# An attention stage's second norm set later in its slots, and its rows turned by DMA transposes instead of TensorE

**Profiler page.** The page is one execution under the profiler, slowest core; times in us unless marked ns, Lnnn a source line. Parts: engine busy times, 40 slices in busy tenths (PEclk is TensorE's granted clock), DMA queues, the critical chain, the costliest instruction groups (busy, mean ns, idle before and its releaser), DMA issues.

```text
span 2056.9 us, 25126 instructions; the slowest of 8 cores (2040.7 to 2056.9 us)
## 1 busy us (share of the span) xinstructions
PE 1873.8 (91%) x9504; PEld 875.5 (43%) x9504; DVE 736.5 (36%) x966; ACT 584.9 (28%) x856; POOL 186.6 (9%) x336
## 2 busy tenths in 40 slices
PE   0778787557999999999999999999999999999998
PEld 0433343223444444444444444444444444444443
DVE  1466555425656565530011000000100001169993
ACT  0344555524434343412021111202030302212220
POOL 4441122201010101000000000000000000000000
PEclk9999999778999999999999999999999999999999
DMA  9994122188599986333000001010100003267751
GB/s 173 179 175 114 42 81 80 65 151 220 147 195 204 192 187 163 123 144 123 16 26 11 31 6 36 6 36 1 41 1 16 26 16 128 103 178 252 237 172 62
DMA packets 74102, 213.86 MB, mean 104 GB/s; under 512 B 6145, under 2 KB 35201, under 8 KB 64386
## 3 DMA queue, kind: packets, MB, share of 16 engines
q1 hardware_dynamic: 53458, 145.12, 22.0%
q0 software_dynamic: 20528, 67.13, 18.5%
HBM read 194.42 MB, written 76.55 MB: 132 GB/s over the span
## 4 chain that ended last, share of the span: by engine, by line
PE 74%; DMA 3%; DVE 1%; issue 0%; ACT 0%; SPq 0%; DVEq 0%; POOL 0%; ACTq 0%; POOLq 0%
PE bank L1127 21%; PE bank L1148 21%; PE bank L1108 10%; PE bank L1085 10%; PE bank L1185 9%; DMA rm_rep<-slot_embeds 1%; PE bank L1097 1%; DMA xn_tm<-L_sp 1%; DVE m_run L1300 1%; DMA reg_h<-se_t 1%; ACT reg_h L1386 0%; SPq L1010 0%; PE bank L1166 0%; PE bank L1195 0%; DVE reg_a L1264 0%
## 5 line engine op out<-in xcount | busy, mean ns | idle before, releaser
L1417 ACT ACTIVATE reg_h<-bank 128x512 bf16<-128x512 f32 x256 | 153.0, 598 | 706.2 <-PE bank L1127 706.2
L1285 DVE TENSOR_TENSOR reg_e<-bank,gb_rep 128x512 bf16<-128x512 f32 x56 | 36.1, 686 | 690.3 <-PE bank L1148 690.3
L1085 PE MATMUL bank<-hx,reg_h 128*128 128x512 bf16 x1024 | 230.2, 384 | 35.6 <-DVE reg_h L1236 19.2
L1148 PE MATMUL bank<-xn_tm,reg_h 128*128 128x512 bf16 x1024 | 226.2, 379 | 0.0
L1148 PE MATMUL bank<-reg_a,reg_h 128*128 128x512 bf16 x1024 | 226.2, 379 | 0.0
L1108 PE MATMUL bank<-reg_a,xn_tm 128*128 128x512 bf16 x1024 | 225.7, 379 | 0.5 <-DVE reg_s L1274 0.5
L1127 PE MATMUL bank<-reg_s,reg_f 128*128 128x512 bf16 x1024 | 222.6, 379 | 0.2 <-DVE reg_s L1274 0.2
L1127 PE MATMUL bank<-reg_s,hx 128*128 128x512 bf16 x1024 | 222.5, 379 | 0.0
L1085 PEld LDWEIGHTS bank<-hx,reg_h 128*128 128x128 bf16 x1024 | 100.9, 99 | 158.8 <-issue 41.5
L1127 PEld LDWEIGHTS bank<-reg_s,hx 128*128 128x128 bf16 x1024 | 100.0, 98 | 121.3 <-issue 0.6
L1148 PEld LDWEIGHTS bank<-reg_a,reg_h 128*128 128x128 bf16 x1024 | 100.3, 98 | 120.7
(11 more groups left out here) (150 smaller groups left out, 1715.2 us busy)
## 6 DMA issues: line engine op xcount, KB each, us to landing
L_sp<-reg_h SPq DMA_DIRECT2D x32, 1024.0 KB, 7.3
xn_tm<-L_sp SPq DMA_DIRECT2D x20, 1024.0 KB, 12.5
rm_rep<-slot_embeds SPq DMA_DIRECT2D x32, 512.0 KB, 8.4
w_bf<-w POOLq DMA_DIRECT2D x12, 1024.0 KB, 12.2
x_b<-x SPq DMA_DIRECT2D x18, 512.0 KB, 4.1
xn_tm<-wmod POOLq DMA_DIRECT2D x32, 256.0 KB, 14.4
x_sp<-x_b SPq DMA_DIRECT2D x16, 512.0 KB, 3.3
reg_h<-se_t POOLq DMA_DIRECT2D x8, 1024.0 KB, 11.3
```

The source lines that it names most:

```text
L1085: mm = e.matmul(bank[nb][:, 0:512], se_g[(i // 4) % 2][:, c:c + 128], hx[:, j * HS + nb * 512:j * HS + (nb + 1) * 512], start=(j == 0), st ...
L1148: mm = e.matmul(bank[4 + 2 * (t % 2) + half][:, 0:512], reg_h[:, hc * 512 + st * 128:hc * 512 + (st + 1) * 128], w2_at(hc, half), start=(h ...
L1285: e.tensor_tensor(dst, bank[4 + 2 * (t % 2) + half][:, 0:512], gb_rep[:, half * 512:(half + 1) * 512], ALU.mult).then_inc(p_ev, 1)
L1417: e.activation(reg_h[:, hc * 512:(hc + 1) * 512], bank[u % 4][:, 0:512], AF.Gelu).then_inc(h_act, 1)
```

**Old kernel.**

- time, median of 3 runs: 2057.12 us (2049.03 to 2297.51)
- the profiled execution: its time, its span: 2058.43 us, 2056.9 us
- spans of the eight cores: 2040.7 to 2056.9 us
- busy: TensorE matmul, VectorE, ScalarE, GpSimd: 91%, 36%, 28%, 9%
- TensorE busy from 300 to 350 us, 350 to 400 us: 34.22 us, 37.03 us of 50
- granted clock from 300 to 350, 350 to 400, 400 to 450 us: 0.92, 0.81, 0.66
- plain loads of x from SP, 512 KB, issue to landing: 4.1 us

**Computes.**

```python
h = _layernorm(x) * (1 + ca) + sa
q, k, v = split(h @ w_qkv)                         # 8 heads of 128
q_phi = elu(q @ proj) + 1;  k_phi = elu(k @ proj) + 1
s = q_phi . k_phi in a window of 7;  attn = (s @ v) / (s.sum(-1) + 1e-8)
x = x + ga * (attn @ w_out + b_out)                # x2 in the kernel
h = _layernorm(x) * (1 + cb) + sb                  # second norm
xn = rms_norm(h, gamma_x);  se = rms_norm(slot_embeds, gamma_slot)
logits = einsum('bsd,etd->bset', xn, se)
...                                                # dispatch, experts, combine
x = x + gb * _L0_ffn_ref(h, ...)
```

**Patch.**

`second_norm` is split: the mean goes to the end of `add_x`, and the two passes run one slot later, between the two masks. `add_x` moves behind the first `attended`. On ScalarE both squares move behind both denominators, and the copies of the turned rows go. The transposes on TensorE go; SP issues a DMA transpose of each tile's rows from `xn_tm` into `hx`. GpSimd normalizes, and SP loads, one tile less far ahead. There is one slot more (27).

```diff
 SP
-                    for i in range(4, 9):
+                    for i in range(4, 8):
                         load_ln(i)
...
+                        t = op_tile(s - 2)
+                        if t is not None:
+                            e.wait_ge(xn_ok, t + 1)
+                            e.dma_start_transpose(
+                                hx[:].rearrange("p (j c) -> p j c", c=HS)
+                                [:, :, t * 128:(t + 1) * 128],
+                                xn_tm[:, t * D:(t + 1) * D]).then_inc(xt_in[t % 2], 16)
-                        if s + 9 < NT:
-                            load_ln(s + 9)
+                        if s + 8 < NT:
+                            load_ln(s + 8)
...
+                    for i in range(2):
+                        e.wait_ge(xt_in[i], 16 * 8)
 GpSimd
+                        if s + 6 < NT:
+                            normalize(s + 6)
                         if op_tile(s - 2) is not None:
                             row_norm(op_tile(s - 2))
-                        if s + 7 < NT:
-                            normalize(s + 7)
 TensorE
-                        if op_tile(s - 2) is not None:
-                            xn_transpose(op_tile(s - 2), s)
 VectorE
                         ev.then_inc(x2_ok, 1)
-
-                    def second_norm(i):
                         m = mean2[:, i:i + 1]
                         e.drain()
...
                         e.drain().then_inc(mean_ok, 1)
+
+                    def second_norm(i):
+                        m = mean2[:, i:i + 1]
...
                             masked(u, 0)
-                        if op_tile(s - 1) is not None:
-                            add_x(op_tile(s - 1))
+                        if op_tile(s - 2) is not None:
+                            second_norm(op_tile(s - 2))
                         if 0 <= u < UNITS:
                             masked(u, 1)
                         if 1 <= s < UNITS:
                             phi_q(s)
                         if 0 <= u < UNITS:
                             attended(u, 0)
+                        if op_tile(s - 1) is not None:
+                            add_x(op_tile(s - 1))
+                        if 1 <= s < UNITS:
+                            phi_k(s)
                         if s + 5 < NT:
                             ev_ln(s + 5)
-                        if 1 <= s < UNITS:
-                            phi_k(s)
                         if 0 <= u < UNITS:
                             attended(u, 1)
                         if s + 7 < NT:
                             stats(s + 7)
-                        if op_tile(s - 1) is not None:
-                            second_norm(op_tile(s - 1))
 ScalarE
+                        if 1 <= s < UNITS:
+                            exp_q(s)
+                        if 0 <= s - 1 < UNITS:
+                            denom(s - 1, 0)
+                        if 1 <= s < UNITS:
+                            exp_k(s)
+                        if 0 <= s - 1 < UNITS:
+                            denom(s - 1, 1)
                         if t2 is not None:
                             e.wait_ge(h2_ok, t2 + 1)
                             e.activation(xn_tm[:, t2 * D:(t2 + 1) * D], h2_b[:], AF.Square,
                                          accum_out=ssn[:, t2:t2 + 1]).then_inc(h2_sq, 1)
-                        if t3 is not None:
-                            e.wait_ge(xt_mm, t3 + 1)
-                            e.activation(hx[:].rearrange("p (j c) -> p j c", c=HS)
-                                         [:, :, t3 * 128:(t3 + 1) * 128],
-                                         t_bf.rearrange("p (j c) -> p j c", c=128), AF.Copy
-                                         ).then_inc(xt_ev, 1)
...
+                        if t1 is not None:
+                            e.wait_ge(x2_ok, t1 + 1)
+                            e.activation(sq_scr[:], x2_b[t1 % 3][:], AF.Square,
+                                         accum_out=ssq2[:, t1:t1 + 1]).then_inc(x2_sq, 1)
+                        if s + 4 < 17:
+                            ev_values(s + 4)
                         if t2 is not None:
                             e.wait_ge(nrm2_ok, t2 + 1)
                             e.activation(xn_tm[:, t2 * D:(t2 + 1) * D], h2_b[:], AF.Copy,
                                          scale=ssn[:, t2:t2 + 1]).then_inc(xn_ok, 1)
...
```

More of the change, by code:

```diff
@@ L38 @@
            17: 11, 18: 12, 19: 13, 21: 14, 22: 15}
-SLOTS = 26
+SLOTS = 27
 BF = ml_dtypes.bfloat16
@@ L220, in build @@
             xn_ok = sem("xn_ok")
-            xt_mm = sem("xt_mm")
-            xt_ev = sem("xt_ev")
+            xt_in = [sem("xt_in%d" % i) for i in range(2)]
             def op_tile(s):
                 return OP_SLOT.get(s)
-            def xt_before(s):
-                return sum(1 for k in OP_SLOT if k + 2 < s)
             def v_before(s):
@@ L356, in _ @@
                     load_pieces(w_out, dr["w_out"], 8, wout_in)
-                    normalize(6)
                     for s in range(SLOTS):
@@ L389, in mod_cols, with ln_transpose @@
                         mm.then_inc(mv_mm, 1)
-                    def ln_transpose(i, s):
+                    def ln_transpose(i):
                         e.wait_ge(ln_ok, i + 1)
@@ L394, in ln_transpose @@
                             e.wait_ge(lt_ev, i)
-                        if s is not None and xt_before(s) >= 1:
-                            e.wait_ge(xt_ev, xt_before(s))
                         for j in range(DJ):
@@ L538, in out_proj @@
                             mm.then_inc(op_mm, 1)
[L540 to L549, removed]
                     e.wait_ge(silu_ok, 1)
@@ L554, in _ @@
                     for i in range(4):
-                        ln_transpose(i, None)
+                        ln_transpose(i)
                     e.wait_ge(proj_in, 16)
@@ L562, in _ @@
                         values(t)
-                    ln_transpose(4, None)
+                    ln_transpose(4)
                     for s in range(SLOTS):
@@ L577, in _ @@
                         if s + 5 < NT:
-                            ln_transpose(s + 5, s)
+                            ln_transpose(s + 5)
                         if 0 <= u < UNITS:
@@ L806, in _ @@
                     for s in range(SLOTS):
-                        t1, t2, t3 = op_tile(s - 1), op_tile(s - 2), op_tile(s - 3)
+                        t1, t2 = op_tile(s - 1), op_tile(s - 2)
+                        if 1 <= s < UNITS:
[6 more added lines that the diff above has]
+                            denom(s - 1, 1)
                         if t2 is not None:
@@ L825, in _ @@
                                          scale=ssn[:, t2:t2 + 1]).then_inc(xn_ok, 1)
[L826 to L835, removed]
                         if s < 3:
```

**After the run.** Change in run time: -1.4%.

The changed kernel took 2021.78 us (median of 4 runs, the lowest 2019.41). Against the kernel before the ratio is 0.9855, with a 95% interval from 0.981 to 0.9899: 1.0 to 1.9% faster.

The account below looks back on a forecast made before the run. The prediction took a ring of TensorE, VectorE and ScalarE to bound the attention slots: of at most 59 us, 30 would be gained, less 3 to 8 at the end, net about 24, giving 2033 us, range 1998 to 2076.

Parts of the forecast that it names:

- a ring of ScalarE and VectorE with TensorE waiting in it: Attention stage, first 417 us: TensorE, VectorE and ScalarE hand work to each other each slot; no engine full while projections run.
- TensorE waits for the first mask behind the norm's passes (25.5 us): Attention slots: VectorE finishes the norm's second pass before masking; TensorE idles 2.13 us in the slot shown, 25.5 over the stage.
- for the weighted result behind ScalarE's square (23.5 us): Attention slots: the denominator sits behind ScalarE's square; TensorE idles 2.11 us in the slot shown, 23.5 over the stage.
- At most 59 us are to be had, about half will be: Attention stage: TensorE's waits of 25.5 and 23.5 us plus 10 us of transposes; about half expected as gain.
- The transposes are worth 10 us at most: TensorE in the attention stage: sixteen groups of transposes at 0.62 us each go, 10 us more to gain.
- ScalarE also loses its copies: ScalarE in the attention stage: its 1.02 us copies go; no gain was stated for them.
- its 30 us: Attention stage: gain left after the new delays, some 2 us for each of the slots with a projection.
- The added wait of the projection for the addition: Slots with a projection: x is added behind the first weighted result, so the projection starts to wait for its banks.
- the passes ahead of the second mask: VectorE in the attention slots: the norm's two passes now delay the second mask by 2.6 us.
- 3 to 8 us lost at the end: End of attention stage: an exposed 256 KB DMA turn of 5 to 10 us replaces 1.01 us transposes and 1.02 us copy.
- the net forecast was 24 us: Whole change: 30 us gained in the attention slots, 3 to 8 us lost at its end, net about 24 us.
- The way to a slower kernel: SP queue: a 20 us turn delays x's loads and stores; kernel near 2150 us; slower by over 2% given 0.20.

**Why the prediction was right about the direction and short in size.**

The main cause: in the attention stage most slots with a projection were set by a ring of ScalarE and VectorE with TensorE waiting in it, and the change took the turning and steps of the norm out of TensorE's way in that ring. The next block's products start at a mean of 430.6 us before and 399.5 after, 31.2 us earlier. From the queries of slot 8 to those of slot 19 it is 19.1 us less: TensorE idles 22.8 us instead of 31.5, 6.2 us of transposes are gone, and 4.2 us come from the same products run faster, at a granted clock of 0.96 against 0.91. With the turning moved to DMA alone, and VectorE's and ScalarE's old orders kept, the next block's products start at 413.0 us; with ScalarE's new order added at 406.1, with VectorE's added at 399.5. With both new orders and TensorE still turning it is 416.4. So the orders bring 14 us and the turning 17, whichever of the two comes first.

- *TensorE waits for the first mask behind the norm's passes (25.5 us) and for the weighted result behind ScalarE's square (23.5 us); the two count together.* The waits were there, adding them was wrong. The mask's fell to 6.2 us, the other stayed at 23.3. With the turning on DMA and ScalarE's new order in place they were 23.6 and 11.0 us; VectorE's new order then made them 6.2 and 23.3, and TensorE idled as much as without it (22.8 and 23.6 us from slot 8 to 19). The 6.6 us that it still brought went with TensorE's busy time, 3.7 us less there at a better clock; what moved the clock is open.
- *At most 59 us are to be had, about half will be, some 2 us in each slot with a projection.* The sum was near (24.1 us up to the start of slot 19's queries, 2.2 of them before the first slot, and 4.8 behind), the spread was not. Slots 10 to 13, three of which also form values, gained nothing: the forecast took no engine to be full while projections run, but TensorE was busy 13.4 of the 14.3 us of slot 10. Slots 8 and 9 gained 10.5 us, 4.6 of them in one wait of 6.99 us, where the old order put GpSimd's first-norm tile and the gate rows ahead of the mask as well; slots 14 to 18 gained 8.8.
- *The transposes are worth 10 us at most, on TensorE; ScalarE also loses its copies* (named, and given no time). This is the step that failed. The turning was worth 17 us and the orders 14, where the forecast drew most of its 30 us from the orders (49 of the 59 us are their two waits); that the sum came near is luck, one term too small and the other too large. With the turning on DMA alone the kernel went from 2055.1 to 2038.5 us. With a stand-in copy put back on ScalarE (of the same size, waiting for nothing, read by nobody) it took 2053.7 us, beside 2054.2 for the kernel before on that chip, although TensorE still turned nothing: the start of the next block's products gave back 14.5 of its 17.6 us. The stand-in held ScalarE 1.35 us and the true copy 0.90, so by an estimate (14.5 x 0.90 / 1.35) about 10 us were the copy's. The stand-in made slots 14, 15 and 16 longer by 1.1, 0.7 and 3.3 us, 1.4 of the last in slower products. Idle time was what misled: ScalarE was busy 28% of the span, yet in that ring a step of about 1 us on it made the slot longer.
- *The added wait of the projection for the addition.* Right and small: 5.4 us. The other cost that was expected, the passes ahead of the second mask, fits the rise of the wait for the weighted result from 11.0 to 23.3 us when VectorE's new order was added last; no run has the passes alone.
- *3 to 8 us lost at the end, a DMA's landing in place of transposes and a copy.* This term failed too: nothing was lost. The DMA transposes landed in 3.1 us, where 5 to 10 had been estimated from a 512 KB load of 4.1 us; from the last scaled rows to the next block it took 5.70 us with either. From slot 19's queries on the stage gained 4.8 us. The turning on DMA alone gained 4.0 of them (51.7 to 47.7 us), and the stand-in copy gave 3.1 of those back (50.8). This is most of why the net forecast was 24 us and the measured gain, 31.2 us to the start of the next block, higher.
- *The way to a slower kernel: a turn of 20 us holding up SP's queue.* It did not happen, at 1.24 us of issue on SP and 3.1 us to landing.

What the prediction did not see is how the parts hang together. VectorE's new order with ScalarE's old one, the turning on DMA, took 2074.07 us, 0.8% slower than before: the square at the head of ScalarE's slot then waits 7.44 us for a norm that has only begun. ScalarE's new order with VectorE's old one took 2031.74: the one buffer of h2 makes the norm wait 2.26 us for the scaled rows. And what the turning costs moves with the orders. In the new ones it is TensorE's transposes (2041.08 us with them): from slot 8 to 19 TensorE is busy 9.1 us more, 6.2 of them in transposes, while a stand-in copy on ScalarE leaves these slots as they are (2026.79 us, one run).

**What to carry to other kernels.**

Where engines wait for each other in turn, find the ring that sets the period and price every step in it, also on an engine that is mostly idle over the span; the same step elsewhere in that engine's order may cost nothing. Do not add up the waits that one engine shows on others in a ring: when one goes, another can take its place. Before a consumer is left early in one engine's program, check that its producer is not moved later in another's: half of such a pair of moves can be slower than none. Work taken off in a stage gained in the slots that the ring limits, and nothing in those that TensorE fills. Compare the granted clock over the same work, not over the same microseconds.

**What the hardware showed that was not expected.**

A DMA transpose of 128 x 1024 bf16 (256 KB) within SBUF landed in 3.0 to 3.6 us after its issue (median 3.1), beside loads and stores of x from the same queue, and took SP 1.24 us to issue (median) where a plain load of x took 0.33 to 0.51:

```profile
L285 SPq DMA_TRANSPOSE hx<-xn_tm x16: 1232/1238/1356, 199.5 to 382.8; - x16
...
DMA to landing us min/median/max: 3.0/3.1/3.6
```

The plain stores of 256 KB in the same trace landed in 2.0 us. The Trainium skill, "Advanced Engine Details and Errata", section "X-Bar Transpose (TRN2)", has transposing DMAs as fast as regular ones; here one landed 1.1 us later than a plain store of its size, so for one DMA of this size the measurement differs. (The stores went from SBUF to HBM; the trace has no plain transfer of that size within SBUF.) It stayed off the path all the same. The page of the profile counts 16,896 more packets under 512 bytes than before (23041 less 6145), 1056 for each transpose if all are theirs.

The shorter stage ran at a better clock over the same work: 0.96 from slot 8 to 19, against 0.91 before, as a mean of the eight cores. The slices from 300 to 350 and from 350 to 400 us seem to say the reverse (0.85 and 0.67 against 0.92 and 0.81), but they hold later slots in the shorter stage. In both kernels eight matmuls of a projection in the last slots took 3.57 us where they take 1.89 earlier, at a granted clock of 0.50 (1.2 GHz); ahead of them in the same slot TensorE had waited 1.85, 2.48 and 1.11 us before the change, 1.82 and 0.59 us after it.
